# An adaptive-norm block on one core: GB gates, output weight and norms of the opening at other places

## The chip, the cores and the metric

The kernel runs on one core of a Trainium2 chip, in one launch. The metric is the device time of one execution in microseconds; the median over several executions counts. The engines are TensorE (PE), VectorE (DVE), ScalarE (ACT), GpSimd (POOL) and SyncE (SP), which here only issues DMAs. Each works through its own instructions in order, and they wait for each other through semaphores.

## What is computed

The block takes 4 batch entries of 1024 tokens and 128 channels, everything in float32. Cut to what matters here:

```
sa, ca, ga, sb, cb, gb = silu(c) @ wmod                   # six rows of 128 per batch entry
ga = (2 * (ga >= 0) - 1) * maximum(abs(ga), 0.25)         # the same for gb
h  = layernorm(x) * (1 + ca) + sa
W  = U @ Vt  with  U, _, Vt = svd(W_scan_raw)             # the polar factor
q, v = h @ W_up.T, h @ W_v.T
for d in 1, 2, 4, ... 512:                                # 10 levels of a scan over the tokens
    shifted = tokens moved down by d, identity in front
    q = shifted + attention over 4 lanes of 32 channels (queries shifted, keys q, values (shifted + q) @ W)
x = x + ga * (q * v @ W_proj.T)
h = layernorm(x) * (1 + cb) + sb
x = x + gb * (mixture of 8 experts, the best 2 of a softmax gate, gelu between w1 and w2)
```

## The kernel before

Tokens lie 8 to a partition, so a batch entry is a tile of 128 x 1024. The program has three parts.

*The opening* (up to about 75 us) holds everything that the scan needs. The polar factor comes from 14 polar steps (11 "grow", 3 "polish"), numbered k = 0 to 13. In a step TensorE forms the gram matrix of the iterate (line 1096), VectorE copies it (1317, 1318), TensorE squares it (1099), VectorE makes a polynomial (1322), TensorE multiplies the iterate and its transpose by it (1102, 1103), and VectorE and ScalarE copy the two results back (1327 and 847). Between these products other work is put by hand: `beside(k, gap)` on TensorE, with three gaps a step, and the `..._STEP` tables on ScalarE and VectorE. That work is the modulation rows (`modulation`), the turned weights (`weights`), and for each batch entry b: mean (`mean_early`), centring on GpSimd (`centre_early`), squares on ScalarE (`squares`), variance (`variance`), inverse root on ScalarE, three small refining operations (`refine_early`, lines 1280, 1282, 1284) and the normalisation (`normalise_early`, 1288) on VectorE, two modulating operations on GpSimd (`modulate_early`, 717 and 720, each over the whole tile), eight transposes on TensorE (982), their copy on ScalarE (`evacuate`), and eight pieces of the product with W_up and W_v (`qv_piece`, 1067; pieces 0 to 3 give Q in `ps_v`, 4 to 7 give V in `ps_t`). Entries 0 to 2 go through all of it in the opening. Entry 3 is normalised there too, but its Q and V come behind stage 1 of the scan (`LATE`, `LATE_AT`). The gates of GA are made on GpSimd (752 to 758); those of GB and the product `w_out` (GA times W_proj) on VectorE, at polar steps 7 and 12 (`gates_early`, 1339).

*The scan* is 40 stages, one for each entry and level, in the list `order`; stages 0, 1 and 2 are level 0 of entries 0, 1 and 2. A stage takes keys (605) and products (618) on GpSimd, sums and a softmax on VectorE, transposes of left and right on TensorE (1005, 1006), the product with the scan weight (1036), terms on VectorE (1414, 1419), their sums on TensorE (1025), and a norm.

*The last part* is the experts: rows are scattered to blocks by indirect DMAs that GpSimd issues (666), each block runs through TensorE, GpSimd writes the results back with indirect DMAs (679), and `final` adds them with GB.

The order on each engine is fixed by the program. PSUM areas are handed around by the counting semaphores `t_full`/`t_free` and `v_full`/`v_free`; `t_use` and `v_use` hold the count from which a use of `ps_t` or `ps_v` is free, in the order of the uses on TensorE. The scan weight `w_scan` is the iterate with lane 0 subtracted in the other lanes.

The tables of the opening, as they were (one number for each entry; k is the polar step):

```python
MEAN_STEP = (-1, 0, 5, 6)
SQUARE_STEP = (0, 1, 7, 8)
VAR_STEP = (1, 3, 8, 10)
NORM_STEP = (2, 4, 9, 11)
GATE_STEP = (7, 12)
```

Of the kernel before, what the change touches and what calls it, by code (L numbers as in the profile page):

```python
# [38 lines left out]
def adaln_block(nc, x, W_up, W_v, W_proj, identity, W_scan_raw, gate_w, w1, w2, c, wmod, out):  # L39
# [47 lines left out]
    with ExitStack() as ctx:  # L87
# [198 lines left out]
        for b in range(LATE):  # L286
            use_for_qv(b)

# [6 lines left out]
        for pair in range(PAIRS):  # L295
# [32 lines left out]
            else:  # L328
# [30 lines left out]
                put(at, "place", pair)  # L359
                put(at, "scatter", pair, 0, 2 * SLOTS)  # L360
# [44 lines left out]
        t_use[order[0]] = 2 * len(t_use) + T_EARLY  # L405
        for n in range(positions):
# [24 lines left out]
        SQUARE_STEP = (0, 1, 7, 8)  # L431
        VAR_STEP = (1, 3, 8, 10)
        NORM_STEP = (2, 4, 9, 11)
        GATE_STEP = (7, 12)
        WEIGHT_STEP = 4

        def transpose_step(b):
            return 3 * b + 5
# [129 lines left out]
        def _(pool):  # L568
# [189 lines left out]
            tt(mod[:, :, GA], sign, size, ALU.mult).then_inc(gates_ready, 1)  # L758
            modulate_early(2, 7)
# [23 lines left out]
        def _(act):  # L783
# [61 lines left out]
            for k in range(POLAR_STEPS):  # L845
# [7 lines left out]
                for b in range(B):  # L853
                    if k == SQUARE_STEP[b]:
                        squares(b)
                    if k == VAR_STEP[b]:
                        inverse_root(b)
                    if b < LATE:
                        if k == transpose_step(b):
                            evacuate(h_t[:], ("h", b))  # L860
                        if k == transpose_step(b) + 2:
                            q_out(b)
                        if k == transpose_step(b) + 3:
                            v_out(b)
            v_out(LATE - 1)
# [83 lines left out]
            for n in range(positions):  # L949
# [3 lines left out]
                if n < STAGES:  # L953
                    act.wait_ge(shifted_ready, n + 1)
                    nc.scalar.activation(expo[:, n % 2], shifted[:, n % 2], ACT.Exp, scale=SCALE).then_inc(expo_ready, 1)
                    if n >= 1 and not late:
                        root_guess(n - 1)
                if n <= STAGES:
                    run_beside(n - 1, does)
# [14 lines left out]
        def _(pe):  # L974
# [84 lines left out]
            def qv_piece(b, i):  # L1059

                if i == 0:
                    pe.wait_ge(v_free, v_use["q", b])
                    pe.wait_ge(t_free, t_use["h", b] + 2)
                if i < 8:
# [8 lines left out]
            def beside(k, gap):  # L1073
# [4 lines left out]
                for b in range(LATE):  # L1078
                    if gap == 2 and k == transpose_step(b):
                        pe.wait_ge(h_ready, b + 1)  # L1080
                        transposes(q_sb[:, b], ("h", b))
                    i = 3 * (k - transpose_step(b) - 1) + gap
                    if 0 <= i < 8:
# [21 lines left out]
            for gap in range(3):  # L1105
                beside(POLAR_STEPS, gap)

            pe.wait_ge(w_scan_ready, 1)
# [60 lines left out]
            both_transposed(0)  # L1169
            for n in range(positions):  # L1170
                if n < STAGES:
                    products(both_t, w_scan[:], order[n], C, order[n])
                if n + 1 < STAGES and not waits_for_neighbour(n + 1):
# [13 lines left out]
        def _(dve):  # L1187
# [102 lines left out]
            def gates_early(part):  # L1290

                sign, size = z[:, 1, 0:B], z[:, 1, B:2 * B]
                gb = mod[:, :, GB]
                if part == 0:
                    dve.wait_ge(t_free, 2)
                    dve.wait_ge(v_free, 2)
                    n = step(ts(sign, gb, 0.0, 0.5, ALU.is_ge, ALU.subtract))
                    after(n)
                    return step(tt(size, gb, sign, ALU.mult))
                after(gated)  # L1300
                n = step(ts(size, size, 0.125, 4.0, ALU.max, ALU.mult))
                after(n)
                return step(tt(gb, sign, size, ALU.mult))

# [7 lines left out]
            refined, gated = {}, 0  # L1312
            for k in range(POLAR_STEPS):
# [12 lines left out]
                dve.wait_ge(next_done, k + 1)  # L1326
                nc.vector.tensor_copy(polar[:, 0], ps_y[:, 0, 0:P]).then_inc(next_copied, 1)
# [6 lines left out]
                if k in GATE_STEP:  # L1334
                    gated = gates_early(GATE_STEP.index(k))
                if k == GATE_STEP[-1]:
                    dve.wait_ge(t_free, 3)
# [263 lines left out]
```

## Time and profile before

| what | value |
|---|---|
| median of 3 runs | 904.19 us (900.47 to 904.94) |
| the profiled execution | 902.69 us, its span 900.9 us |
| granted TensorE clock, mean of the span | 0.875 of full |
| busy: PE | 709.1 us (79%), 3910 instructions |
| busy: VectorE | 612.4 us (68%), 877 instructions |
| busy: ScalarE | 269.2 us (30%), 670 instructions |
| busy: GpSimd | 665.0 us (74%), 499 instructions |

The span is the time from the first to the last instruction of the profiled execution. Shares over the whole span mix three parts with different limits, so they tell little about a change in the opening; what the opening is worth is read from windows and from the timelines there. In a row of a timeline stand the start, the duration, the engine, the line of the program, the operation, what it writes and reads, how many instructions are merged in the row, and in brackets the idle time before it and what ended that. L12 is line 12 of the kernel before. The clock of TensorE is given as a share of its full speed: 1.0 is 2.4 GHz, 0.5 is 1.2 GHz.

### The profile page before, as it was taken

Reading aid. Unit: us, or ns where it says so; the run is one execution under the profiler, and the core shown is the slowest. Engines: PE = TensorE matmul, PEld = TensorE weight load, DVE = VectorE, ACT = ScalarE, POOL = GpSimd, SP = SyncE. Lnnn points to the kernel's source line nnn. Section 1 sums busy time; section 2 is a strip of 40 time slices with the busy share of each in tenths; the row PEclk is TensorE's granted clock in tenths of the full one; section 3 lists DMA queues with packets and bytes.
Section 4 is the critical chain, followed back from the end, with each engine's and each line's share of the span. In section 5 each row is a group of like instructions: output and inputs, shape, how many; then the busy total and the mean of one; then the engine's idle time right before and its main releaser. Section 6 shows DMA issues by size and latency. Waiting matters only on the chain. (4 is left out here: it accounts for less than half of the span.)

```text
span 900.9 us, 12024 instructions
## 1 busy us (share of the span) xinstructions
PE 709.1 (79%) x3910; PEld 534.2 (59%) x3910; DVE 612.4 (68%) x877; ACT 269.2 (30%) x670; POOL 665.0 (74%) x499
## 2 busy tenths in 40 slices
PE   6678998889988888889865667767655699999981
PEld 4567776656556555555444445434333699999971
DVE  6677799999999999999977666876556630000033
ACT  3332322222222222222221211122111546656640
POOL 7887599988898898889883566568885627777761
PEclk9888999989899989999878856777777879999996
DMA  9900011101111111111100000011114237787773
GB/s 273 198 26 24 24 47 47 47 24 48 48 47 34 38 47 47 37 35 47 48 10 14 24 23 24 23 42 42 44 44 112 62 90 204 207 236 224 222 264 151
DMA packets 56515, 73.14 MB, mean 81 GB/s; under 512 B 7156, under 2 KB 32804, under 8 KB 56456
## 3 DMA queue, kind: packets, MB, share of 16 engines
q1 hardware_dynamic: 50728, 62.76, 24.9%
q0 software_dynamic: 4544, 9.38, 2.9%
q8 instruction: 34, 0.56, 0.3%
q10 hardware_dynamic: 1184, 0.24, 0.1%
q14 instruction: 25, 0.20, 0.1%
HBM read 34.72 MB, written 16.66 MB: 57 GB/s over the span
## 5 line engine op out<-in xcount | busy, mean ns | idle before, releaser
L1025 PE MATMUL ps_h<-terms,eye 128*128 128x512 f32 x480 | 255.3, 689 | 92.6 <-DVE terms L1414 92.6
L618 POOL TENSOR_TENSOR prod<-left,keys 128x768 f32<-128x768 f32 x160 | 285.9, 1811 | 18.2 <-DMA left<-ident_row 14.2
L1025 PEld LDWEIGHTS ps_h<-terms,eye 128*128 128x128 f32 x480 | 101.3, 222 | 220.4 <-issue 209.4
L1414 DVE TENSOR_TENSOR terms<-att,ps_v 128x1024 f32<-128x1024 f32 x120 | 138.9, 1212 | 33.4 <-PE ps_v L1036 33.1
L1354 DVE TENSOR_REDUCE score<-prod 128x48 f32<-128x1536 f32 x80 | 137.1, 1745 | 32.3 <-POOL prod L618 32.3
L627 POOL TENSOR_TENSOR q_sb<-left,z 128x512 f32<-128x512 f32 x78 | 97.2, 1268 | 79.0 <-DVE z L1390 78.9
L880 ACT ACTIVATE z_sq<-ps_h 128x512 f32<-128x512 f32 x80 | 47.8, 597 | 295.6 <-PE ps_h L1025 295.6
L679 POOL DMA_INDIRECT back_y<-prod,back_row x78 | 76.6, 982 | 43.0 <-ACT prod L942 23.4
L1542 DVE TENSOR_TENSOR v_sb<-v_sb,q_sb 128x1024 f32<-128x1024 f32 x4 | 4.9, 1224 | 138.4 <-DMA q_sb<-back_y 138.4
L1036 PEld LDWEIGHTS ps_v<-w_scan,both_t 128*128 128x128 f32 x640 | 83.3, 206 | 22.7 <-issue 14.1
L1036 PE MATMUL ps_v<-w_scan,both_t 128*128 128x128 f32 x640 | 85.9, 292 | 7.3 <-ACT counts L914 4.5
L1164 PE MATMUL ps_y<-w_sb,hid_t 128*128 x624 | 85.1, 281 | 3.3 <-ACT prod L942 2.5
L1153 PE MATMUL ps_h<-rows_t,w_now 128*128 128x128 f32 x624 | 84.6, 280 | 3.7 <-DMA w_now<-in_L_ffn_w_dram 3.7
L1164 PEld LDWEIGHTS ps_y<-w_sb,hid_t 128*128 128x128 f32 x624 | 78.0, 196 | 4.2 <-issue 4.2
L1153 PEld LDWEIGHTS ps_h<-rows_t,w_now 128*128 128x128 f32 x624 | 78.2, 197 | 4.0 <-DMA w_now<-in_L_ffn_w_dram 4.0
L666 POOL DMA_INDIRECT sorted_h<-h,row x64 | 63.0, 984 | 19.3 <-issue 16.0
L605 POOL TENSOR_TENSOR keys<-q_sb 128x768 f32<-128x768 f32 x40 | 73.0, 1825 | 4.9
L812 ACT ACTIVATE both_t<-ps_t 128x512 f32<-128x512 f32 x80 | 46.9, 594 | 51.8 <-PE ps_t L1011 35.7
L1002 PE MATMUL ps_t<-eye_and,q_sb 128*128 128x128 f32 x448 | 62.0, 281 | 0.0
L1002 PEld LDWEIGHTS ps_t<-eye_and,q_sb 128*128 128x128 f32 x448 | 55.1, 191 | 6.8 <-issue 5.6
L936 ACT ACTIVATE hid_t<-ps_h 128x512 f32<-128x512 f32 x78 | 46.6, 597 | 39.3 <-PE ps_h L1153 39.3
L1360 DVE TENSOR_REDUCE ps_y<-z_sq 128x32 f32<-128x1024 f32 x40 | 48.9, 1222 | 13.8 <-ACT z_sq L880 13.6
(203 smaller groups left out, 926.6 us busy)
## 6 DMA issues: line engine op xcount, KB each, us to landing
w_now<-in_L_ffn_w_dram SPq DMA_DIRECT2D x78, 256.0 KB
left<-q_sb SPq DMA_DIRECT2D x36, 224.0 KB
prod<-sorted_h SPq DMA_DIRECT2D x18, 260.0 KB, 3.8
sorted_h<-terms SPq DMA_DIRECT2D x2, 1300.0 KB, 20.4
sorted_h<-terms SPq DMA_DIRECT2D x2, 1235.0 KB, 18.5
x_sb<-in_L_attn_x_dram SPq DMA_DIRECT2D x4, 512.0 KB, 6.4
v_sb<-back_y SPq DMA_DIRECT2D x4, 512.0 KB, 4.3
q_sb<-back_y SPq DMA_DIRECT2D x4, 512.0 KB, 5.9
```

The costliest lines, as they stand in the source:

```text
L605: tt(keys[:], q4[:, :, 1:LANES, :], q4[:, :, 0:1, :].to_broadcast([P, J, KEYS, HD]), ALU.subtract).then_inc(keys_ready, 1)
L618: tt(prod[:, n % 2, :, l], l4[:, :, l:l + 1, :].to_broadcast([P, J, KEYS, HD]), keys[:], ALU.mult).then_inc(pool_prod, 1)
L627: tt(q_sb[:, b, at], left[:, n % LEFTS, at], z[:, n % 2, at], ALU.add).then_inc(ready, 1)
L666: nc.gpsimd.indirect_dma_start(out=sorted_h[pair], out_offset=bass.IndirectOffsetOnAxis(ap=row[:, pair, k, i:i + 1], axis=0), in_=h2[:, i, ...
L679: nc.gpsimd.indirect_dma_start(out=back_y[pair], out_offset=bass.IndirectOffsetOnAxis(ap=back_row[:, buf, k:k + 1], axis=0), in_=rows_sb[: ...
L1002: last = nc.tensor.matmul(into, q_sb[:, b, j], eye_and[:, level - 3], start=j == slots[0], stop=False)
L1025: last = nc.tensor.matmul(ps_h[:, half], eye[:], terms[:, half * J // 2:(half + 1) * J // 2, :, m], start=(m == 0), stop=(m == KEYS - 1))
L1036: last = nc.tensor.matmul(ps_v[:, j * width:(j + 1) * width], src_t[:, j * P:(j + 1) * P], rhs, start=True, stop=True)
L1153: last = nc.tensor.matmul(ps_h[:, h % 2, f * P:(f + 1) * P], w1_now[:, h % WEIGHT_BUFFERS, f * P:(f + 1) * P], rows_t[:, h % 2], start=Tru ...
L1164: last = nc.tensor.matmul(ps_y[:, 1, 0:C], hid_t[:, y % 2, f], w2_sb[:, bass.ds(e, 1), f, :].rearrange("p a c -> p (a c)"), start=(f == 0) ...
L1354: nc.vector.tensor_reduce(score[:, n % 2, :, lanes, 1:], prod[:, n % 2, :, lanes], AX, ALU.add).then_inc(summed, 1)
L1414: last = tt(terms[:, :, :, m], att[:, s, :, :, m:m + 1].to_broadcast([P, J, LANES, HD]), v4[:, :, 1 + m:2 + m].to_broadcast([P, J, LANES, ...
```

## The change

- The GB gates leave VectorE's polar steps 7 and 12 and come as `gate_rows` in the last part, on VectorE behind `place`.
- `w_out` leaves VectorE's step 12 and goes to GpSimd, behind the gates of GA.
- Squares, variance and normalisation of entries 2 and 3 come one polar step sooner.
- The transposes of entries 1 and 2 come one gap later: in gap 0 of steps 9 and 12, where they were in gap 2 of steps 8 and 11.
- For entry 2 (`SPLIT`) only Q is made in the opening. The four pieces of V come on TensorE behind the products of scan stage 0, and ScalarE copies them out behind stage 0's exponential.
- In the last polar step VectorE writes `w_scan` straight from PSUM, without a copy of the iterate in between, and TensorE waits for `w_scan` behind the transposes of stage 0.

The diff, cut to its core:

```diff
-        for b in range(LATE):
+        SPLIT = LATE - 1
+        for b in range(SPLIT):
             use_for_qv(b)
+        t_use["h", SPLIT] = 2 * len(t_use) + T_EARLY
+        v_use["q", SPLIT] = len(v_use) + V_EARLY
...
                 put(at, "place", pair)
+                put(at, "gate_rows")
                 put(at, "scatter", pair, 0, 2 * SLOTS)
...
         t_use[order[0]] = 2 * len(t_use) + T_EARLY
+        t_use["v", SPLIT] = 2 * len(t_use) + T_EARLY
...
         MEAN_STEP = (-1, 0, 5, 6)
-        SQUARE_STEP = (0, 1, 7, 8)
-        VAR_STEP = (1, 3, 8, 10)
-        NORM_STEP = (2, 4, 9, 11)
-        GATE_STEP = (7, 12)
+        SQUARE_STEP = (0, 1, 6, 7)
+        VAR_STEP = (1, 3, 7, 9)
+        NORM_STEP = (2, 4, 8, 10)
         WEIGHT_STEP = 4
-
-        def transpose_step(b):
-            return 3 * b + 5
+        TURN_GAP = (17, 27, 36)
+        TURN_OUT, Q_OUT, V_OUT = (5, 8, 11), (7, 10, 13), (8, 11)
...
             tt(mod[:, :, GA], sign, size, ALU.mult).then_inc(gates_ready, 1)
+            pool.wait_ge(gates_ready, 1)
+            pool.wait_ge(t_free, 3)
+            tt(w_out[:], mod[:, :, GA], w_t[:, 2:3].to_broadcast([P, B, C]), ALU.mult).then_inc(w_out_ready, 1)
             modulate_early(2, 7)
...
-                    if b < LATE:
-                        if k == transpose_step(b):
-                            evacuate(h_t[:], ("h", b))
-                        if k == transpose_step(b) + 2:
-                            q_out(b)
-                        if k == transpose_step(b) + 3:
-                            v_out(b)
-            v_out(LATE - 1)
+                    if b < LATE and k == Q_OUT[b]:
+                        q_out(b)
+                    if b < SPLIT and k == V_OUT[b]:
+                        v_out(b)
+                for b in range(LATE):
+                    if k == TURN_OUT[b]:
+                        evacuate(h_t[:], ("h", b))
...
                     nc.scalar.activation(expo[:, n % 2], shifted[:, n % 2], ACT.Exp, scale=SCALE).then_inc(expo_ready, 1)
                     if n >= 1 and not late:
                         root_guess(n - 1)
+                    if n == 0:
+                        v_out(SPLIT)
...
                 for b in range(LATE):
-                    if gap == 2 and k == transpose_step(b):
+                    i = 3 * k + gap - TURN_GAP[b] - 1
+                    if i == -1:
                         pe.wait_ge(h_ready, b + 1)
                         transposes(q_sb[:, b], ("h", b))
-                    i = 3 * (k - transpose_step(b) - 1) + gap
-                    if 0 <= i < 8:
+                    if 0 <= i < (8 if b < SPLIT else 4):
                         qv_piece(b, i)
...
-            for gap in range(3):
-                beside(POLAR_STEPS, gap)
-
-            pe.wait_ge(w_scan_ready, 1)
...
             both_transposed(0)
+            pe.wait_ge(w_scan_ready, 1)
             for n in range(positions):
                 if n < STAGES:
                     products(both_t, w_scan[:], order[n], C, order[n])
+                if n == 0:
+                    for i in range(4, 8):
+                        qv_piece(SPLIT, i)
...
                 dve.wait_ge(next_done, k + 1)
+                if k == POLAR_STEPS - 1:
+                    after(step(nc.vector.tensor_copy(w_scan[:, 0:HD], ps_y[:, 0, 0:HD])))
+                    break
                 nc.vector.tensor_copy(polar[:, 0], ps_y[:, 0, 0:P]).then_inc(next_copied, 1)
...
-                if k in GATE_STEP:
-                    gated = gates_early(GATE_STEP.index(k))
-                if k == GATE_STEP[-1]:
-                    dve.wait_ge(t_free, 3)
-                    dve.wait_ge(gates_ready, 1)
-                    tt(w_out[:], mod[:, :, GA], w_t[:, 2:3].to_broadcast([P, B, C]), ALU.mult).then_inc(w_out_ready, 1)
-            after(gated)
-            dve.wait_ge(next_copied, GROW_STEPS + POLISH_STEPS + 1)
-
-            nc.vector.tensor_copy(w_scan[:, 0:HD], polar[:, 0, 0:HD])
-            tt(w_scan[:, HD:].rearrange("p (m d) -> p m d", d=HD), polar[:, 0, HD:].rearrange("p (m d) -> p m d", d=HD),
-               polar[:, 0, 0:HD].rearrange("p (m d) -> p m d", m=1).to_broadcast([P, KEYS, HD]),
+            tt(w_scan[:, HD:].rearrange("p (m d) -> p m d", d=HD), ps_y[:, 0, HD:P].rearrange("p (m d) -> p m d", d=HD),
+               w_scan[:, 0:HD].rearrange("p (m d) -> p m d", m=1).to_broadcast([P, KEYS, HD]),
                ALU.subtract).then_inc(w_scan_ready, 1)
...
+            def gate_rows():
+                sign, size = z[:, 1, 0:B], z[:, 1, B:2 * B]
+                gb = mod[:, :, GB]
+                k = step(ts(sign, gb, 0.0, 0.5, ALU.is_ge, ALU.subtract))
+                after(k)
+                k = step(tt(size, gb, sign, ALU.mult))
+                after(k)
+                k = step(ts(size, size, 0.125, 4.0, ALU.max, ALU.mult))
+                after(k)
+                after(step(tt(gb, sign, size, ALU.mult)))
```

`gates_early`, which is gone, did the same four operations in two halves.

## Rows read from the trace of the kernel before

**Rows 1.** Windows: stretch, length, busy time per engine (instructions), PEclk, DMA, GB/s

```profile
60.00:70.00 10.00, 5.28 (x27) 4.75 (x26) 7.81 (x8) 0.87 (x2) 9.92 (x5) 0.67 0.01 2
...
90.00:100.00 10.00, 9.99 (x60) 7.51 (x59) 8.65 (x15) 3.24 (x8) 3.83 (x3) 1.00 0.01 5
...
120.00:130.00 10.00, 9.73 (x56) 6.93 (x55) 9.76 (x15) 2.16 (x6) 9.25 (x6) 1.00 0.15 52
```

**Rows 2.** Timeline of VectorE, last steps: start, duration, line, out<-in [idle before <-releaser]

```profile
64.31 0.29 DVE L1327 COPY polar<-ps_y 128x128 f32<-128x128 f32 x1 [1.42 <-PE ps_y L1103]
64.52 0.66 DVE L1301 TENSOR_SCALAR z<-z 128x512 f32<-128x512 f32 x1
65.21 2.71 DVE L1303 TENSOR_TENSOR mod<-z 128x512 f32<-128x512 f32 x1
67.84 2.82 DVE L1339 TENSOR_TENSOR w_out<-mod,w_t 128x512 f32<-128x512 f32 x1
...
73.46 0.29 DVE L1327 COPY polar<-ps_y 128x128 f32<-128x128 f32 x1 [1.42 <-PE ps_y L1103]
```

**Rows 3.** Timeline of VectorE, polar steps 7 to 12

```profile
40.74 0.69 DVE L1299 TENSOR_TENSOR z<-mod,z 128x512 f32<-128x512 f32 x1
...
43.31 0.29 DVE L1327 COPY polar<-ps_y 128x128 f32<-128x128 f32 x1 [0.81 <-PE ps_y L1103]
...
48.65 0.29 DVE L1327 COPY polar<-ps_y 128x128 f32<-128x128 f32 x1 [0.33 <-PE ps_y L1103]
48.86 1.22 DVE L1288 TENSOR_TENSOR v_sb<-v_sb,stat 128x1024 f32<-128x1024 f32 x1
...
51.95 0.29 DVE L1327 COPY polar<-ps_y 128x128 f32<-128x128 f32 x1 [0.80 <-PE ps_y L1103]
...
53.41 1.55 DVE L1249 TENSOR_SCALAR stat<-stat 128x8 f32<-128x8 f32 x1
...
55.94 0.78 DVE L1280 TENSOR_TENSOR stat<-stat 128x8 f32<-128x8 f32 x1
56.75 0.17 DVE L1282 SCALAR_TENSOR_TENSOR stat<-stat 128x8 f32<-128x8 f32 x1
56.95 1.70 DVE L1284 SCALAR_TENSOR_TENSOR stat<-stat 128x8 f32<-128x8 f32 x1
...
58.77 2.70 DVE L1288 TENSOR_TENSOR v_sb<-v_sb,stat 128x1024 f32<-128x1024 f32 x1
61.39 0.28 DVE L1317 COPY gram<-ps_h 128x128 f32<-128x128 f32 x1
```

**Rows 4.** Timeline of GpSimd, from the gates of GA to stage 0's keys

```profile
41.83 1.27 POOL L754 TENSOR_TENSOR z<-mod,z 128x512 f32<-128x512 f32 x1
43.19 1.94 POOL L756 TENSOR_SCALAR z<-z 128x512 f32<-128x512 f32 x1
...
50.16 2.35 POOL L717 TENSOR_TENSOR v_sb<-v_sb,mod 128x1024 f32<-128x1024 f32 x1 [3.68 <-DVE v_sb L1288]
52.58 2.34 POOL L720 TENSOR_TENSOR q_sb<-v_sb,mod 128x1024 f32<-128x1024 f32 x1
54.88 1.80 POOL L605 TENSOR_TENSOR keys<-q_sb 128x768 f32<-128x768 f32 x1
```

**Rows 5.** Timeline of all engines: entry 1's transposes and first Q piece

```profile
44.71 1.07 PE L982 MATMUL ps_t<-eye,q_sb 128*128 128x128 f32 x8 [1.44 <-ACT v_sb L812]
...
46.61 0.68 PE L1067 MATMUL ps_v<-w_t,h_t 128*128 128x128 f32 x4 [0.61 <-ACT h_t L812]
```

**Rows 6.** Timeline of all engines: TensorE behind the polar loop

```profile
76.12 0.46 PE L1005 MATMUL ps_t<-eye,q_sb 128*128 128x128 f32 x2 [0.73 <-issue]
...
86.19 5.32 PE L1025 MATMUL ps_h<-terms,eye 128*128 128x512 f32 x12
```

**Rows 7.** Timeline of GpSimd in the last part, beside VectorE's additions

```profile
864.55 1.65 POOL L679 DMA_INDIRECT back_y<-prod,back_row  x1 [0.30 <-issue]
866.50 0.97 POOL L679 DMA_INDIRECT back_y<-prod,back_row  x1 [0.30 <-issue]
```

More of the change, by code:

```diff
@@ L1063, in qv_piece @@
                     pe.wait_ge(t_free, t_use["h", b] + 2)
+                if i == 4:
+                    pe.wait_ge(t_free, t_use["v", b])
                 if i < 8:
@@ L1288, in normalise_early @@
                 tt(v_sb[:, b], v_sb[:, b], per_token(stat[:, b, 7]), ALU.mult).then_inc(normed, 1)
[L1290 to L1299, printed above, removed]
-                after(gated)
-                n = step(ts(size, size, 0.125, 4.0, ALU.max, ALU.mult))
-                after(n)
-                return step(tt(gb, sign, size, ALU.mult))
             def means_early(k):
@@ L1311, in _ @@
             means_early(-1)
-            refined, gated = {}, 0
+            refined = {}
             for k in range(POLAR_STEPS):
@@ L1333, in _ @@
                     normalise_early(NORM_STEP.index(k), refined[k])
-                if k in GATE_STEP:
-                    gated = gates_early(GATE_STEP.index(k))
-                if k == GATE_STEP[-1]:
-                    dve.wait_ge(t_free, 3)
-                    dve.wait_ge(gates_ready, 1)
-                    tt(w_out[:], mod[:, :, GA], w_t[:, 2:3].to_broadcast([P, B, C]), ALU.mult).then_inc(w_out_ready, 1)
-            after(gated)
-            dve.wait_ge(next_copied, GROW_STEPS + POLISH_STEPS + 1)
-            nc.vector.tensor_copy(w_scan[:, 0:HD], polar[:, 0, 0:HD])
-            tt(w_scan[:, HD:].rearrange("p (m d) -> p m d", d=HD), polar[:, 0, HD:].rearrange("p (m d) -> p m d", d=HD),
-               polar[:, 0, 0:HD].rearrange("p (m d) -> p m d", m=1).to_broadcast([P, KEYS, HD]),
+            tt(w_scan[:, HD:].rearrange("p (m d) -> p m d", d=HD), ps_y[:, 0, HD:P].rearrange("p (m d) -> p m d", d=HD),
+               w_scan[:, 0:HD].rearrange("p (m d) -> p m d", m=1).to_broadcast([P, KEYS, HD]),
                ALU.subtract).then_inc(w_scan_ready, 1)
@@ L1571, in _ @@
                                "modulate": lambda b: modulate(B + b, b, CB, None), "choose": choose,
-                               "weigh": weigh, "place": place_rows, "final": final,
+                               "weigh": weigh, "place": place_rows, "final": final, "gate_rows": gate_rows,
                                "finish_own": finish_own, "variance_own": variance_own})
```

## The prediction, made before the changed kernel ran

> **What bounds the kernel now.** I read the busy time in windows first, then the timelines of single engines over the opening, and the chain of waits last. The listed pieces of that chain only begin at 667 us, so for the opening the releasers in the timelines stand in for it. In the stretch from 60 to 70 us TensorE is busy 5.28 of 10 us at a granted clock of 0.67, and VectorE 7.81; from 90 to 100 us TensorE is busy 9.99 of 10, from 120 to 130 VectorE 9.76 [rows 1]. So behind the opening one engine is always full, and whatever the opening gives up or takes is carried to the end. Inside the opening the bound is the polar loop: 14 steps in which TensorE and VectorE hand each other small products. A step ends when VectorE copies the new iterate (line 1327). Step 12 ends at 64.31, step 13 at 73.46 [rows 2]. The last one takes 9.15 us, while a step with a whole normalisation in it takes 3.30 (48.65 to 51.95) [rows 3]. What fills it is the second half of the GB gates and the output weight on VectorE: 0.66, 2.71 and 2.82 us, until 70.66 [rows 2]. VectorE works in order, so the gram copy of step 13, and TensorE with it, waits behind them. The two long ones run beside GpSimd multiplications, and such pairs take turns: a VectorE instruction that works in SBUF alone waits until the GpSimd tensor_tensor under way has ended. The reader sees it on the 128x8 tensor_scalar of 1.55 us, which ends as the GpSimd operation from 52.58 ends [rows 3, 4], and on the normalisation of entry 3, 2.70 where entry 2's took 1.22 [rows 3].
>
> **The change, part by part.** All times are on the clock of the profiled execution.
>
> Up to the polynomial of step 8, some 1.1 us ahead of its copy at 43.31 [rows 3], nothing moves. In step 7 the variance of entry 2 (a reduction, about 1.2 as between the copy at 51.95 and 53.41, and a small operation) replaces the first half of the GB gates (two operations like the one of 0.69 at 40.74) [rows 3]: the same length. ScalarE squares entry 2 a step sooner, with time to spare.
>
> *Step 8* gets the three refining operations of entry 2, 0.17 each when free [rows 3]. They start at about 42.4, inside the GpSimd gates' tensor_tensor (41.83 to 43.10) [rows 4]: the first waits 0.7. The others fall beside the GpSimd tensor_scalar of 1.94 us from 43.19 [rows 4]. The tensor_scalar before it ended just ahead of 41.83, and a VectorE tensor_tensor with two SBUF inputs went through beside it in 0.69 for 512 elements (40.74) [rows 3], so I count 0.1 each. The step ends at 43.8 instead of 43.3. Bounds: 43.4 if nothing waits, 46.6 if each waits for a whole operation.
> The Trainium skill (SBUF — State Buffer, "Who interferes with whom") says that the shared ports are held for a whole instruction and the other engine fully blocks; for tensor_tensor the rows agree, for GpSimd's tensor_scalar the 0.69 beside 1.94 us speaks against it. By that rule step 8 ends at 46.6.
>
> *Step 9.* The normalisation of entry 2 (1.22) ends at 45.2. Entry 1's transposes now stand behind the product of step 9, not ahead of it; they start when V of entry 0 has been copied out, at about 44.75. From transposes to the first Q piece took 1.90 (44.71 to 46.61) [rows 5]. From there to the copy took 2.04, with the squaring and the polynomial in it, which are now done earlier; I take 1.2, between 0.8 and 2.04. Step 9 ends at 47.85, before at 48.65 [rows 3].
>
> *GpSimd.* It takes over w_out: one tensor_tensor of 128x512, like the gates' 1.27 [rows 4], so 1.3. It no longer lies in idle time: the gates end at about 46.6, w_out at 47.95, and entry 2's modulation, for which VectorE is ready at 45.2, runs from 48.0 (50.16 before) [rows 4]. Queued behind are entry 2's modulation, the keys and products of stage 0 and entry 3's modulation. They have cover: the products would be done near 63 and are wanted near 70. Without it w_out costs its 1.3.
>
> *Step 10* gets the variance of entry 3 ahead of it, then refining and normalising. The small variance operation (49.25) is caught by the modulation's first multiplication, 48.0 to 50.35; the first refining operation (51.4) by its second, until 52.8; the next by the keys (1.80 [rows 4]), until 54.65; the third fits into the gap before the products, as the 0.17 one at 56.75 did [rows 3]. The normalisation is caught by the first product, which has the keys' shape, so about 1.8, and ends near 57.8. So the next gram copy comes at 57.75; its counterpart, the gram copy behind entry 3's normalisation, stood at 61.39 [rows 3]. That is 3.6 earlier, but with one step more to do.
>
> *The rest.* Before, 12.1 us were left from there to the last copy (61.39 to 73.46) [rows 2, 3]. After: the end of step 11, 2.92 as from 61.39 to 64.31 at the lower clock [rows 2, 3], gives 60.7. Step 12: V of entry 1 goes out, 1.4 from the copy to the transposes (as from 43.31 to 44.71 [rows 3, 5]); then entry 2's transposes, 1.90 and another 0.9 because their matmuls (1.07 [rows 5]) run at half clock; then 1.2: 66.0. Step 13 carries two Q pieces and nothing else of weight on VectorE: at most 3.30 [rows 3], I take 2.95. The last product lands at 69.0 instead of 73.46: **4.45 us gained**. If the clock comes back at 61 or two microseconds later than 64.4, this is 6 or 3.
>
> *Behind the loop.* The scan weight comes straight from PSUM: one copy and one semaphore pass less, about 0.5 us, and the wait for it moves behind the first transposes. It had cover: from the last copy to the first transposes 2.66 us passed [rows 2, 6], filled by V of entry 2 and its copies. That half of V now runs behind stage 0's products. Waiting behind it in TensorE's queue are stage 1's transposes, which also wait for ScalarE to empty V, and ScalarE does that behind stage 0's exponential. Work of the same size in another order: 12.73 from the last copy to the sums of stage 0 (86.19) [rows 2, 6], now about 12.5. Gain 0.2, bounds -0.5 and +0.7 as a loss.
>
> *The last part.* The GB gates, four operations, come on VectorE behind the place rows, where it is idle until its results are wanted 120 us later. But GpSimd then starts the scatter, and its queue of indirect DMAs is what the last part runs on. The nearest row: the indirect DMA that met VectorE's tensor_tensor took 1.65, the next one 0.97 [rows 7]. I take +0.3, between 0 and 2.8 (all four operations in the way).
>
> Sum: -4.45 - 0.2 + 0.3 = -4.35. The profiled execution took 902.69, 900.9 of it span and 1.8 around it: 898.3. The median of the three runs, 904.19, is 1.5 above it; by it the sum gives 899.8. All four executions lie from 900.47 to 904.94, mean 903.1. I predict 899.0.
>
> **The rivals.** *A. GpSimd's tensor_scalar blocks fully.* For: the refining operations come where GpSimd has gates in a row. Against: the 0.69 [rows 3]. The second operation waits until 45.15, the third for the last gate operation until 46.6, the normalisation for w_out until 47.9 and ends at 49.1. Step 9 then ends at 51.0, 3.2 late; the catches of step 10 end on the same GpSimd grid, and the gram copy comes at 60.65 instead of 57.75. Left: -1.5, so 901.2.
> This is the rule of the Trainium skill named above (SBUF — State Buffer, "Who interferes with whom").
> *B. The stall is only passed on.* The third refining operation of entry 3 misses the gap, as the third one did before (1.70 at 56.95 [rows 3]): one product more, 1.8. Left: -2.55, so 900.1.
> *C. The clock returns sooner.* TensorE has no 5 us hole at the end of the loop any more. If it is granted the full clock from 61 on, or never loses it, step 11 and 12 shrink by 1.5 to 2.5: -6 to -7, so 896.
> *D. The clock stays low into stage 0 (slower).* The waits of step 10 leave TensorE as idle as those of step 13 did. Behind the loop TensorE is the bound (9.99 of 10) [rows 1], so each microsecond of its work at half clock costs one more. From 9 us of low clock behind the loop on (4.5 us of work) the gain is gone; at 22 us, 11 of them lost, the kernel takes 909.3. Against: in steps 11 to 13 TensorE has work without a hole, and before it had the full clock back within the first steps of such a stretch.
>
> **How the numbers follow.** Forecast 0.55, A 0.16, B 0.12, C 0.11, D 0.06. The forecast's own range is 896.5 to 901, from the bounds of the clock, the Q pieces and the last part. The range reaches from C to A and to the upper runs shown: 895 to 904.5. A measurement of this kernel can tell about 0.5% from no change, here 4.5 us, so the bound of faster is 899.7. The forecast gives 0.34 to faster and 0.21 to the same; C is faster; A and most of B are the same; B's lower end is faster; of D two thirds are slower by that much (over 908.7). Faster 0.47, same 0.49, slower 0.04.
>
> **What would show it.** In the timeline of VectorE after the change: the last product in the loop near 69; no VectorE instruction above 1.3 us in the last three steps; step 8 ending near 43.8 (A: 46.6); the refining operations of entry 3 stretched twice (B: three times), one normalisation near 2.5. In the granted clock: 0.5 around 58 to 64 and 1.0 at the loop's end. From the last product to stage 0's sums about 12.5. On GpSimd no more than one stretched operation at the start of the scatter. I am wrong if the sums of stage 0 start later than 84, or start near 81.5 and the end doesn't follow them.

## The result: 895.66 us, 0.8% less than before

| | before | after |
|---|---|---|
| median of 10 runs each | 902.03 us (899.41 to 904.94) | 895.66 us (889.68 to 899.97) |
| ratio, 95% interval | | 0.9921 (0.9896 to 0.9946) |
| the profiled execution | 902.69 us, span 900.9 us | 894.29 us, span 892.5 us |
| last copy of the polar loop | 73.46 | 67.87 |
| normalising multiplication of stage 0 (VectorE, line 1378 of after) | 94.87 | 89.08 |
| the same of stage 39 | 694.76 | 688.90 |

The interval says 0.54% to 1.04% faster: 4.9 to 9.4 us; the two medians alone lie 0.7% apart. The traces say where it arises: the polar loop ends 5.59 us earlier, the normalising multiplication of stage 0 comes 5.79 earlier, and 39 stages later the lead is still 5.86. What is between that and the 8.4 us of the two profiled executions lies in the last part, whose length changes from one execution to the next (see the end).

VectorE in polar steps 8 to 13 of the kernel after; columns as in [rows 2, 3]. Lines 1324 and 1322 are the copies that end a step, 1256 is the reduction of the variance and 1258 its small operation, 1289 to 1293 are the refining operations, 1297 the normalisation, 1311 the gram copy.

```profile
41.34 0.59 DVE L1258 TENSOR_SCALAR stat<-stat 128x8 f32<-128x8 f32 x1
...
42.74 0.53 DVE L1289 TENSOR_TENSOR stat<-stat 128x8 f32<-128x8 f32 x1
43.30 0.17 DVE L1291 SCALAR_TENSOR_TENSOR stat<-stat 128x8 f32<-128x8 f32 x1
43.51 0.46 DVE L1293 SCALAR_TENSOR_TENSOR stat<-stat 128x8 f32<-128x8 f32 x1
43.89 0.28 DVE L1324 COPY polar<-ps_y 128x128 f32<-128x128 f32 x1
...
48.09 0.29 DVE L1324 COPY polar<-ps_y 128x128 f32<-128x128 f32 x1 [1.45 <-PE ps_y L1112]
48.29 1.21 DVE L1256 TENSOR_REDUCE stat<-q_sb 128x8 f32<-128x1024 f32 x1
49.54 0.80 DVE L1258 TENSOR_SCALAR stat<-stat 128x8 f32<-128x8 f32 x1
...
51.32 1.44 DVE L1289 TENSOR_TENSOR stat<-stat 128x8 f32<-128x8 f32 x1
52.80 1.72 DVE L1291 SCALAR_TENSOR_TENSOR stat<-stat 128x8 f32<-128x8 f32 x1
54.56 0.17 DVE L1293 SCALAR_TENSOR_TENSOR stat<-stat 128x8 f32<-128x8 f32 x1
54.64 0.28 DVE L1324 COPY polar<-ps_y 128x128 f32<-128x128 f32 x1
54.84 2.69 DVE L1297 TENSOR_TENSOR v_sb<-v_sb,stat 128x1024 f32<-128x1024 f32 x1
57.46 0.28 DVE L1311 COPY gram<-ps_h 128x128 f32<-128x128 f32 x1
...
60.33 0.29 DVE L1324 COPY polar<-ps_y 128x128 f32<-128x128 f32 x1 [1.42 <-PE ps_y L1112]
...
64.98 0.29 DVE L1324 COPY polar<-ps_y 128x128 f32<-128x128 f32 x1 [1.44 <-PE ps_y L1112]
...
67.87 0.19 DVE L1322 COPY w_scan<-ps_y 128x32 f32<-128x32 f32 x1 [0.80 <-PE ps_y L1112]
```

Step 13, 9.15 us in [rows 2], is 2.89 here. GpSimd over the same stretch, to be read beside it (755 to 759 are gates of GA, 764 is `w_out`, 720 and 723 the modulation of entry 2):

```profile
39.96 1.93 POOL L755 TENSOR_SCALAR z<-mod 128x512 f32<-128x512 f32 x1
41.98 1.26 POOL L757 TENSOR_TENSOR z<-mod,z 128x512 f32<-128x512 f32 x1
43.33 1.95 POOL L759 TENSOR_SCALAR z<-z 128x512 f32<-128x512 f32 x1
...
46.71 1.30 POOL L764 TENSOR_TENSOR w_out<-mod,w_t 128x512 f32<-128x512 f32 x1
47.97 2.35 POOL L720 TENSOR_TENSOR v_sb<-v_sb,mod 128x1024 f32<-128x1024 f32 x1
50.39 2.35 POOL L723 TENSOR_TENSOR q_sb<-v_sb,mod 128x1024 f32<-128x1024 f32 x1
52.70 1.80 POOL L608 TENSOR_TENSOR keys<-q_sb 128x768 f32<-128x768 f32 x1
54.64 8.06 POOL L621 TENSOR_TENSOR prod<-left,keys 128x768 f32<-128x768 f32 x4
```

From step 9 on, each stretched VectorE operation ends as a GpSimd tensor_tensor ends: 49.54 + 0.80 = 50.34 with the row of 47.97, 51.32 + 1.44 = 52.76 with that of 50.39, 52.80 + 1.72 = 54.52 with the keys. The first row, 41.34 + 0.59 = 41.93, ends with a tensor_scalar, that of 39.96.

Windows of the kernel after; columns as in [rows 1]:

```profile
54.00:56.00 2.00, 1.02 (x5) 1.02 (x6) 1.97 (x4) 0.00 (x0) 1.86 (x2) 0.77 0.68 247
56.00:58.00 2.00, 0.77 (x4) 0.48 (x4) 1.93 (x3) 0.00 (x0) 2.00 (x2) 0.50 0.06 15
...
60.00:62.00 2.00, 1.65 (x9) 1.38 (x8) 0.68 (x3) 1.36 (x3) 2.00 (x2) 0.52 0.00 0
62.00:64.00 2.00, 1.39 (x11) 1.23 (x12) 0.39 (x2) 1.09 (x2) 2.00 (x2) 1.00 0.00 0
...
60.00:70.00 10.00, 9.03 (x65) 8.05 (x64) 4.24 (x12) 3.96 (x9) 9.78 (x6) 0.90 0.01 2
```

The clock is at half from about 55 to 62 and full from there on. From 60 to 70 us TensorE is now busy 9.03 of 10 at 0.90, against 5.28 at 0.67 in [rows 1]. Three TensorE rows fix the places behind that: the transposes of entry 2, its first Q piece, and the sums of stage 0 (the counterpart of 86.19 in [rows 6]).

```profile
61.92 1.06 PE L989 MATMUL ps_t<-eye,q_sb 128*128 128x128 f32 x8 [0.35 <-ACT v_sb L818]
...
63.82 0.68 PE L1076 MATMUL ps_v<-w_t,h_t 128*128 128x128 f32 x4 [0.61 <-ACT h_t L818]
...
80.40 5.32 PE L1032 MATMUL ps_h<-terms,eye 128*128 128x512 f32 x12
```

The cast of the rows and the first of the four moved gate operations (lines 1531 to 1537) on VectorE in the last part, and the first indirect DMAs of the scatter on GpSimd:

```profile
738.19 0.18 DVE L1525 CAST row<-row_f 128x32 int32<-128x32 f32 x1
738.28 0.42 DVE L1531 TENSOR_SCALAR z<-mod 128x512 f32<-128x512 f32 x1
```

```profile
738.44 0.32 POOL L652 COPY h<-tags 128x16 f32<-128x16 f32 x1 [4.85 <-DVE row L1525]
739.55 1.21 POOL L669 DMA_INDIRECT sorted_h<-h,row  x1 [0.80 <-POOL h L652]
741.07 0.97 POOL L669 DMA_INDIRECT sorted_h<-h,row  x1 [0.30 <-issue]
```

The same cast and the second indirect DMA in the trace of before:

```profile
744.34 0.18 DVE L1537 CAST row<-row_f 128x32 int32<-128x32 f32 x1
```

```profile
746.88 0.97 POOL L666 DMA_INDIRECT sorted_h<-h,row  x1 [0.30 <-issue]
```

There the copy took 0.20 and the first indirect DMA 1.00. From the cast of the rows to the second indirect DMA, before took 746.88 - 744.34 = 2.54 us and after 741.07 - 738.19 = 2.88: the gates cost 0.34 there.

### The profile page after: what moved, and what is told of

Same layout as the page of the kernel before. It is cut to its first block and busy times, and to the rows that moved or that the text cites. A ratio compares the mean times of both kernels' runs of the same rounds, so it can differ in the third digit from the quotient of the medians.

```text
span 892.5 us, 12022 instructions
## 1 busy us (share of the span) xinstructions
PE 705.3 (79%) x3910; PEld 529.8 (59%) x3910; DVE 607.0 (68%) x875; ACT 269.3 (30%) x670; POOL 666.2 (75%) x500
```

## The experiments

**How they are compared.** The whole times of single executions differ by several microseconds for reasons that lie outside the opening, so the runs are compared by places in the trace: c6 is the copy that ends polar step 6 (the change touches nothing on VectorE and TensorE before it), T the last copy of the loop, Z0 stage 0's normalising multiplication. Each step is given from the copy before it to its own, in us.

| kernel | time | step 7 | 8 | 9 | 10 | 11 | 12 | 13 | c6 to T | T to Z0 | c6 to Z0 |
|---|---|---|---|---|---|---|---|---|---|---|---|
| before | 902.69 | 3.49 | 3.57 | 5.34 | 3.30 | 6.62 | 5.74 | 9.15 | 37.21 | 21.41 | 58.62 |
| before_again | 904.25 | 3.49 | 3.57 | 6.48 | 3.30 | 6.62 | 5.68 | 9.21 | 38.35 | 21.25 | 59.60 |
| after | 894.29 | 3.49 | 4.01 | 4.20 | 6.55 | 5.69 | 4.65 | 2.89 | 31.48 | 21.21 | 52.69 |
| after_again | 898.53 | 3.48 | 4.01 | 4.20 | 6.56 | 5.67 | 4.76 | 2.88 | 31.55 | 21.22 | 52.77 |
| gates_only | 894.79 | 3.49 | 2.88 | 5.57 | 3.29 | 6.62 | 5.50 | 2.88 | 30.23 | 21.67 | 51.90 |
| old_steps | 894.22 | 3.49 | 2.89 | 5.33 | 3.30 | 6.62 | 5.08 | 2.89 | 29.60 | 21.22 | 50.82 |
| fill | 894.34 | 3.50 | 4.00 | 4.20 | 6.56 | 4.76 | 4.46 | 2.88 | 30.36 | 21.23 | 51.59 |
| no_split | 898.76 | 3.49 | 4.00 | 4.19 | 6.55 | 5.68 | 5.12 | 2.88 | 31.91 | 21.22 | 53.13 |
| old_turns | 898.65 | 3.50 | 4.01 | 5.06 | 7.45 | 5.68 | 7.48 | 2.89 | 36.07 | 21.21 | 57.28 |
| old_turns_fill | 900.36 | 3.49 | 4.01 | 6.22 | 6.28 | 4.78 | 5.34 | 2.88 | 33.00 | 21.22 | 54.22 |
| late_norm | 890.19 | 3.50 | 4.01 | 4.19 | 2.88 | 2.88 | 4.46 | 2.88 | 24.80 | 21.23 | 46.03 |
| late_norm_old | 889.52 | 3.49 | 2.89 | 5.33 | 3.31 | 2.88 | 4.46 | 2.89 | 25.25 | 21.22 | 46.47 |

The last two times are medians of four runs, the others single executions; the places are those of one profiled execution of each kernel.

**after_again and before_again: how far the landmarks repeat.** Both kernels unchanged, profiled once more.

> The changed kernel once more, unchanged, to see what repeats. Theory: the opening is fixed by waits, so the last polar product is copied at 67.9 and the normalising multiplication of stage 0 starts at 89.1, both within 0.5 us; what differs between executions (889.7 to 900.0) lies in the last part, behind 689 us. Rival: the clock of TensorE falls and returns elsewhere in each execution, and the opening moves by 1.5 us or more with it.

> The kernel before, unchanged, profiled once more, to see how far its landmarks repeat. If the gain is the loop's: from the copy of step 6 to the last one 37.2 +- 0.2, from there to stage 0's normalising multiplication 21.4 +- 0.1, while the opening up to step 6, the 40 stages and the last part may each differ from the first execution by 1 to 4 us, as they do among the other kernels. If executions of one kernel differed in the loop too, by a microsecond or more, the loop's gain of 5.6 would be no firmer than that.

After repeats within 0.1 us from c6 to Z0. Before does not: its loop took 1.14 more, all of it in step 9, where the clock fell early in that execution:

```profile
46.00:48.00 2.00, 1.65 (x9) 1.38 (x8) 0.49 (x2) 1.67 (x5) 0.69 (x1) 0.50 0.00 0
```

Only old_turns_fill also shows a low clock in step 9. These two executions ran on another chip than the other eight of the experiments; whether the chip makes the difference was not tried. So the loop's gain is 5.7 in the pair that was shown first and up to 6.9 with the other execution of before; from c6 to Z0 it is 5.9 to 6.9.

T to Z0 is 21.25 to 21.67 in the three executions that copy the iterate for the scan weight, 21.21 to 21.23 in the nine that write it straight from PSUM: a gain between nothing and 0.5, of the size that was forecast. The longest of the three, gates_only, has a cause in its trace. There the subtraction of lane 0 works in SBUF alone (first row), starts beside a GpSimd multiplication that began at 67.96 and took 2.39, and ends with it; in after (second row) one of its inputs lies in PSUM, and it is done long before the keys that GpSimd works on from 67.40 to 69.22:

```profile
68.05 2.41 DVE L1337 TENSOR_TENSOR w_scan<-polar 128x96 f32<-128x96 f32 x1
```

```profile
68.09 0.26 DVE L1332 TENSOR_TENSOR w_scan<-ps_y,w_scan 128x96 f32<-128x96 f32 x1
```

TensorE waits 1.58 us for the scan weight in gates_only. In before the subtraction took 0.24. So writing the scan weight from PSUM keeps a catch away that gates_only has.

**gates_only: the GB gates and `w_out` off VectorE, nothing else.** On the kernel before:

```diff
+                put(at, "gate_rows")
...
-        GATE_STEP = (7, 12)
...
+            pool.wait_ge(gates_ready, 1)
+            pool.wait_ge(t_free, 3)
+            tt(w_out[:], mod[:, :, GA], w_t[:, 2:3].to_broadcast([P, B, C]), ALU.mult).then_inc(w_out_ready, 1)
...
```

> The kernel before with one part of the change: GB gates to the last part, output weight to GpSimd; norms, transposes and V of entry 2 as they were. Theory 1 (this part alone carries the gain): without the 9.15 us step at the end the last product is copied at 66.5 to 68.5 (73.46 before, 67.87 after the whole change), stage 0's normalising multiplication at 88 to 90 (94.87 before, 89.08 after). Theory 2 (the norms one step sooner carry a good part): the last copy at 70 or later.

The first expectation came: T at 67.63, Z0 at 89.30. From c6 to Z0 51.90: 6.7 less than before, more than the whole change's 5.9. Step 13 gives 6.27 of it and step 8 0.69. By these single executions the other parts together cost 0.8; gates and `w_out` were not tried apart.

**old_steps: all of the change, but squares, variance and normalisation at the steps of before.**

```diff
-        SQUARE_STEP = (0, 1, 6, 7)
-        VAR_STEP = (1, 3, 7, 9)
-        NORM_STEP = (2, 4, 8, 10)
+        SQUARE_STEP = (0, 1, 7, 8)
+        VAR_STEP = (1, 3, 8, 10)
+        NORM_STEP = (2, 4, 9, 11)
```

> The changed kernel with squares, variances and norms of entries 2 and 3 back at their old polar steps. Theory 1: the moved norms give nothing or cost, since entry 3's operations meet GpSimd either way, now with one polar step less in front of them: the last copy at 65.5 to 67.5, stage 0's normalising multiplication at 87 to 88.7. Theory 2: the move is part of the gain, and the last copy comes at 69 or later, the multiplication at 90 or later.

50.82 from c6 to Z0, 1.9 less than after: the moved norms are a loss, as the first expectation had it (T at 66.84, Z0 at 88.06). The two kernels have the same catches on VectorE (stretched beyond its free time, the work of entry 3 loses 4.9 us in after and 5.0 here). What differs is what TensorE does meanwhile. VectorE and TensorE of old_steps in step 12:

```profile
59.07 2.69 DVE L1297 TENSOR_TENSOR v_sb<-v_sb,stat 128x1024 f32<-128x1024 f32 x1
61.69 0.28 DVE L1311 COPY gram<-ps_h 128x128 f32<-128x128 f32 x1
```

```profile
59.79 1.91 PE L989 MATMUL ps_t<-eye,q_sb 128*128 128x128 f32 x8
62.02 0.79 PE L1108 MATMUL ps_h<-gram 128*128 128x128 f32 x2 [0.31 <-DVE gram L1311]
```

The transposes of entry 2, even at half clock (1.91), run inside entry 3's stretched normalisation, and the square waits 0.31. Step 12 pays once for both, 5.08. In after the normalisation stands alone in step 11 and the transposes alone in step 12: 5.69 and 4.65. The same shift makes step 10 6.55 instead of 3.30, while step 11 loses the stall that it had (6.62). Steps 10 to 12 are 16.89 in after and 15.00 here; steps 8 and 9 together are equal, 8.21 and 8.22. This account is read from the rows; no run moves the transposes alone under the normalisation, and part of the 1.9 can be the low clock, which costs after 1.1 (the next run). It is low in steps 11 and 12 of old_steps too, and old_steps with a full clock was not run.

**fill: what the low clock costs.** The change, with TensorE given spare products (used nowhere) where it waits in steps 10 and 11:

```diff
             def beside(k, gap):
+                for _ in range({(10, 2): 10, (11, 0): 7}.get((k, gap), 0)):
+                    nc.tensor.matmul(ps_h[:, 1, 2 * P:3 * P], eye[:], eye[:], start=True, stop=True)
```

> The changed kernel with 17 matmuls that nobody reads, put where TensorE waits in polar steps 10 and 11 (10 behind step 10, 7 in gap 0 of step 11). Theory (the low clock from about 55 to 62 costs about a microsecond): the granted clock stays at 1.0, the step from gram copy to iterate copy behind entry 3's normalisation falls from 2.87 to about 2.0, the last copy comes at 66.5 to 67.0 and stage 0's multiplication at 87.7 to 88.3. Rival (what the forecast missed is not the clock): the last copy stays at 67.9 or comes later by the time of the matmuls themselves.

```profile
56.00:58.00 2.00, 2.00 (x19) 1.86 (x17) 2.00 (x1) 0.00 (x0) 2.00 (x2) 1.00 0.35 91
```

The clock stays at 1.00 through the loop. Step 11 falls by 0.93 and step 12 by 0.19: the low clock is worth 1.1 us in the changed loop. T at 67.32 and Z0 at 88.55 are 0.3 later than expected, because c6 already came 0.57 later in this execution.

**no_split: entry 2's V back in the opening.**

```diff
-                    if 0 <= i < (8 if b < SPLIT else 4):
+                    if 0 <= i < 8:
...
-                if n == 0:
-                    for i in range(4, 8):
-                        qv_piece(SPLIT, i)
```

> The changed kernel with all of V of entry 2 back in the opening (its four pieces in gap 2 of step 13 and behind the loop, copied out behind the loop). The forecast's reasoning: the same work in another order, so from the last copy of the loop to the normalising multiplication of stage 0 it takes 21.4 to 21.7 us (21.21 after the whole change, 21.41 before), a loss of 0.2 to 0.5. Rival (the split carries a good part of the gain): 22.5 us or more.

T to Z0 is 21.22, as with the split; the 0.2 to 0.5 that were expected are not there. The four pieces of V moved, they were not saved. The loop is 0.4 longer, in step 12, where the transposes took 1.55 because the clock came back later; after_again, with the split, has 0.1 of that. A gain of 0 to 0.4, not shown to be the split's.

**old_turns: the transposes of entries 1 and 2 back in their old gaps.**

```diff
-        TURN_GAP = (17, 27, 36)
+        TURN_GAP = (17, 26, 35)
```

> The changed kernel with the transposes of entries 1 and 2 one gap earlier, as they were (gap 2 of steps 8 and 11, ahead of the next step's product). Theory: they then hold up that product, and steps 9 and 12 take 0.2 to 0.8 us more each; from the copy of step 6 to the last copy 31.9 to 33 us (31.48 with the whole change). Rival: no difference, since entry 2's normalisation has moved and VectorE sets the pace of step 9: 31.3 to 31.7.

The loss was 4.6 us in the loop, far more than expected. VectorE, TensorE and a window of this run:

```profile
51.25 2.36 DVE L1258 TENSOR_SCALAR stat<-stat 128x8 f32<-128x8 f32 x1
...
57.24 0.28 DVE L1324 COPY polar<-ps_y 128x128 f32<-128x128 f32 x1
```

```profile
64.32 1.94 PE L989 MATMUL ps_t<-eye,q_sb 128*128 128x128 f32 x8 [1.44 <-ACT v_sb L818]
```

```profile
66.00:68.00 2.00, 1.65 (x8) 1.38 (x7) 0.49 (x2) 0.64 (x2) 2.00 (x1) 0.50 0.00 0
```

Two things add up. The first is the order: step 9 is 0.86 longer with the transposes ahead of its gram product; the variance operation then arrives just as the second modulating operation starts, and waits for all of it (2.36 instead of 0.80). Step 10 ends 20.02 behind c6 instead of 18.25. The second is the clock: TensorE, which waits from 62.9 to 64.3 for ScalarE to empty V, is at half clock nearly all the time from 60 to 70 (0.51 in the mean), and step 12 takes 7.48.

**old_turns_fill: which of the two it is.** The same kernel with spare products in those waits:

```diff
             def beside(k, gap):
+                for _ in range({(10, 0): 10, (11, 0): 8, (11, 2): 5}.get((k, gap), 0)):
+                    nc.tensor.matmul(ps_h[:, 1, 2 * P:3 * P], eye[:], eye[:], start=True, stop=True)
```

> The transposes of entries 1 and 2 back in the gaps of before, everything else as in the changed kernel, and TensorE given spare products (their results are used nowhere) in the three stretches in which it waited in the kernel with the old turns: 10 in step 10 behind the gram product, 8 in step 11 at the same place, 5 at the end of step 11. With the old turns alone the loop took 36.07 us from the copy of step 6 to the last one, 4.6 more than the change as it is. Theory: most of it is the clock, which was at 0.5 from 54 to 56 and from 60 to 70 us there; the rest are catches on VectorE one GpSimd operation later. Then the clock stays at 1.0 here, entry 2's transposes take 1.06 instead of 1.94, step 12 falls from 7.48 to 5.1 to 5.7, step 11 from 5.68 to 4.7 to 4.9, and the loop takes 32.5 to 33.5. Rival, the order alone does it (transposes ahead of the gram product, catches one operation later): step 12 stays above 6.8 and the loop above 35, whatever the clock.

The clock stays at 1.00 from 50 us on, and steps 11 and 12 fall by 0.90 and 2.14: the low clock cost this order 3.0 us. But it costs the changed order 1.1 too (fill). Against fill, both at full clock from step 10 on, the old turns cost 2.6. So of the 4.6 us between the two orders 2.6 are the order and 2.0 the clock. Step 10 ends 20.00 behind c6 as in old_turns, although step 9 was 1.16 longer here (a low clock from 46 to 49): GpSimd's order, not TensorE, sets that end. With the norms at their old steps the old turns cost little: gates_only has them, and no split, and only 0.6 more in the loop than old_steps.

**late_norm and late_norm_old: entry 3's norm out of the loop.** In after entry 3's Q and V are made behind stage 1 in any case. Here its variance follows the scan weight, its refining and normalising come in stage 1, and its modulation on GpSimd in stage 1 too:

```diff
-        VAR_STEP = (1, 3, 7, 9)
-        NORM_STEP = (2, 4, 8, 10)
+        VAR_STEP = (1, 3, 7)
+        NORM_STEP = (2, 4, 8)
...
-            modulate_early(3, 8)
...
+                if n == LATE_AT:
+                    modulate_early(3, 8)
...
+            variance(LATE, LATE)
             dve.wait_ge(emptied, 16 * PAIRS * 2)
...
+                    if n == LATE_AT:
+                        normalise_early(LATE, refine_early(LATE))
```

> The changed kernel with entry 3 taken out of the loop: its variance on VectorE behind the scan weight, its inverse root on ScalarE behind V of entry 2, its refining and normalising on VectorE in stage 1, its modulation on GpSimd in stage 1. Theory (what is left of the loop's stalls is entry 3's small operations and normalisation waiting for GpSimd): steps 10 and 11 take 3.0 to 3.4 us each instead of 6.55 and 5.69, the clock doesn't fall, from the copy of step 6 to the last copy 25 to 27 us (31.48), the rest follows it, stage 0's normalising multiplication at 83 to 85, the whole 4 to 6 us faster than the changed kernel. Rival 1 (another wait, by TensorE or ScalarE, comes last there): 29 us or more in the loop. Rival 2 (the work comes back in stage 1): the loop is shorter, but the multiplication of stage 1 or 2 is not earlier than with the whole change.

late_norm_old is the same with entry 2 at its old steps, `SQUARE_STEP` (0, 1, 7, 8), `VAR_STEP` (1, 3, 8), `NORM_STEP` (2, 4, 9).

> As late_norm, with the squares, variance and norm of entry 2 at their old polar steps (7, 8, 9). With entry 3 gone, the theory says that it hardly matters: what step 8 gains (2.9 instead of 4.0 us), step 9 gives back to the normalisation (5.3 instead of 4.2), so the loop ends within 0.5 us of late_norm. Rival: the old steps are better by the 1.9 us that old_steps showed.

VectorE of late_norm, the ends of steps 10, 11 and 13, and entry 3's normalisation:

```profile
51.96 0.29 DVE L1326 COPY polar<-ps_y 128x128 f32<-128x128 f32 x1 [0.80 <-PE ps_y L1114]
...
54.84 0.29 DVE L1326 COPY polar<-ps_y 128x128 f32<-128x128 f32 x1 [0.80 <-PE ps_y L1114]
...
62.18 0.19 DVE L1324 COPY w_scan<-ps_y 128x32 f32<-128x32 f32 x1 [0.80 <-PE ps_y L1114]
...
79.30 1.22 DVE L1299 TENSOR_TENSOR v_sb<-v_sb,stat 128x1024 f32<-128x1024 f32 x1
```

```profile
58.00:60.00 2.00, 1.85 (x14) 1.73 (x15) 0.29 (x1) 0.28 (x1) 2.00 (x2) 1.00 0.04 8
```

Steps 10 and 11 are 2.88 each, the clock stays at 1.00 from 38 us to the end of the loop, and the normalisation that took 2.69 beside a product takes 1.22 in a place where GpSimd is idle. From c6 to Z0 46.03, 6.7 less than after. The work does not come back in the first stages: the multiplications of stages 1 and 2 follow Z0 by 15.67 and 28.13 us, in after by 15.68 and 28.14. The whole takes 890.19 us (888.94 to 891.40), 0.9864 of before (0.9835 to 0.9893); late_norm_old 889.52 (887.58 to 894.59), 0.9845 (0.9817 to 0.9873). Both medians lie below the kernel after's 895.66, by 5.5 and 6.1; the three were not run side by side, and their ranges overlap. Between the two there is 0.4 us in the opening: for entry 2 it hardly matters which step its norm is in.

## Why the prediction came out as it did

The time, 895.66, lies in the range, near its lower end; the outcome that was given the highest chance, the same within 0.5% (0.49), was not what came. The forecast itself stood on the side of faster by no more than 0.7 us (899.0 against 899.7); what made the same likelier were A and most of B, and neither happened.

**Steps 8 to 11: right, step 8 partly by luck.** Step 8 was to end at 43.8 and ended at 43.89; step 9 47.85 and 48.09; `w_out` was to be done at 47.95 and modulation to start at 48.0, measured 48.01 and 47.97. The catches of step 10 came one by one as foretold: until 50.35, 52.8 and 54.65, measured 50.34, 52.76 and 54.52; the third refining operation took 0.17 in the gap, so B was wrong. The normalisation ended at 57.5 (57.8), step 11 at 60.33 (60.7). The rule behind these catches was put too wide: the reduction at 48.29 works in SBUF alone too and took 1.21 inside the multiplication of 47.97, no more than the 1.2 that the sum counts for it. In step 8 two errors met. "Nothing moves" up to its polynomial was wrong: the variance operation at 41.34 was caught (0.59), and the polynomial came 2.65 behind step 7 instead of 2.47. The first refining operation, which started later for that, then waited less than the 0.7 counted; it took 0.53 in all.

**A was wrong in step 8, but its catch exists.** The second and third refining operations of entry 2 took 0.17 and 0.46 beside GpSimd's tensor_scalar of 1.95 us (43.33 to 45.28), the normalisation behind them a free 1.21, and step 8 ended 2.7 earlier than by A. But the variance operation at 41.34 ended with the tensor_scalar of 39.96 (41.93 and 41.89), and before had already shown such a catch, which the prediction did not weigh against its 0.69 (beside the tensor_scalar from 39.81, 1.93 us): a 128x8 operation that ended at 45.16, as the tensor_scalar from 43.19 did (45.13):

```profile
44.76 0.40 DVE L1249 TENSOR_SCALAR stat<-stat 128x8 f32<-128x8 f32 x1
```

What decides it was not tried. The Trainium skill (SBUF — State Buffer, "Who interferes with whom") has the other engine fully block for a whole instruction; here the waits behind GpSimd's tensor_tensor (0.80, 1.44, 1.72) agree, and beside its tensor_scalar some operations wait to the end and others don't.

**Step 12: the step that failed.** "Another 0.9 because their matmuls run at half clock" was the mis-sized term of the part called *The rest*: the clock was assumed back at 64.4, and it was back by 62. The transposes of entry 2 came at 61.92 and took 1.06. From them to the first Q piece 1.90 passed (61.92 to 63.82), just what the prediction takes from a stretch at full clock, so the 0.9 measured nothing. Step 12 took 4.65 instead of 5.3, and with the 0.4 that step 11 ended early and the 0.06 of step 13 the last copy stood at 67.87, not 69.0: 5.6 us gained in the loop, not 4.45. The prediction itself priced this case ("If the clock comes back at 61 or two microseconds later than 64.4, this is 6 or 3"), and rival C, which holds it, got 0.11. C was right on the direction and nearly on when the clock returns. Its price, 1.5 to 2.5 less for a clock back at 61 or never lost, fits only the second: behind c6 the forecast's loop is 32.75 long (69.0 less 36.25), after's 31.48 and that of fill, where the clock never falls, 30.36. Why the clock returned when it did was not tried, and it is not fixed: in no_split it was back later and step 12 took 5.12.

**The level before.** 899.0 was set between 898.3 and 899.8, from executions of before with a mean of 903.1. Over ten runs the median is 902.03. The -4.35 on that level is 897.7; with what the traces show instead, 5.8 gained up to the stages and 0.3 lost at the scatter, it is 896.6; the last 0.9 is inside the interval. The rivals' times are counted from 902.69, so beside the 899.0 they stand 0.7 too low.

**Behind the loop and the last part: right.** 12.5 us from the last copy to stage 0's sums were forecast, and 80.40 - 67.87 = 12.53 measured. The gates were to cost 0.3 at the scatter, measured 0.34, with one DMA stretched (1.21) and the copy ahead of it (0.32).

**D did not come.** The clock was full before stage 0, and no run shows a changed kernel with a low clock behind the loop. A longer low clock inside the loop does cost: with the old turns it was at half until 70, and 3.0 us came back when it was kept full.

**What the prediction did not ask.** It costed the change as one, in order of time, and so never saw that two of its parts work against each other: gates_only alone gives 6.7 us, and the moved norms cost 1.9 (old_steps against after; 0.8 of it is left when the clock is kept full in after alone, as in fill). The forecast "3.6 earlier, but with one step more to do" was true, and the sign of that trade was left unexamined.

## What to carry to other kernels

Two stalls of different engines that fall into the same step can cost one of them, and moved apart cost both, as the rows of old_steps and after suggest; before moving work earlier, look at which other wait it lies under. Where one engine's operations are caught by another's, taking them out of the chain gained here (late_norm, 6.7 us), and taking them to another step of it lost (1.9). Holes in TensorE's work cost more than their own length here, since the clock fell with them (1.1 us in after, 3.0 with the old turns), so a change of order is costed with the clock row beside it.

## What the runs showed of the hardware

- VectorE's small operations between SBUF tiles wait for the GpSimd tensor_tensor under way to end (0.80, 1.44, 1.72, 2.36, by where in it they arrive, and 0.17 when free). Its reduction does not (1.21 inside 2.35), nor does a subtraction with one input in PSUM (0.26, against 2.41 with both in SBUF). Beside GpSimd's tensor_scalar some wait and some don't: the operation at 41.34 took 0.59 and ended with it, the one at 43.51 took 0.46 in the midst of the next. The end of a step full of small operations is set by GpSimd's grid: step 10 ended 20.02 and 20.00 us behind c6 although step 9 differed by 1.16.
- The same program was granted a different clock in the opening of two executions, perhaps on two chips: step 9 of before took 5.34 and 6.48 us. Spare products in TensorE's waits went with a clock of 1.00 for the rest of the loop in both kernels that had them.
- Outside the opening the executions differ more than the change: from stage 0's to stage 39's multiplication 595.8 to 600.6 us, from there to the end 203.6 to 208.6, in no order that follows the edits. What makes them differ was not tried. For changes of under 1% single whole times decide nothing; places in the trace that the change can reach do.
